# The gated layer of a fused cross-attention kernel: rounded weighing, split turned tiles and values, four key buffers

## The chip, the cores and the metric

The kernel runs on one NeuronCore of one Trainium2 chip. Five engines work side by side: TensorE (PE; its weight loads are PEld), VectorE (DVE), ScalarE (ACT), GpSimd (POOL) and SyncE (SP), which here only issues DMAs. The metric is the device time of one execution in microseconds; the median of the runs counts.

## The reference

Four cross-attention layers work on x (8 batches of 112 rows, 512 wide) against one context (8 batches of 375 rows, 512 wide). Two grouped layers of 32 heads and the fourth, which attends twice and ends in an MLP, are the same before and after. The change lies in the third, gated layer:

```python
a = _layer_norm(audio_kv, ln_gamma, ln_beta)                      # the context
Q = (hidden_states @ Wq.T).reshape(B, Tt, 16, 32).transpose(0, 2, 1, 3)   # Tt = 112
K = (a @ Wk.T).reshape(B, Ta, 16, 32).transpose(0, 2, 1, 3)               # Ta = 375
V = (a @ Wv.T).reshape(B, Ta, 16, 32).transpose(0, 2, 1, 3)
scores = jnp.einsum('bhtd,bhsd->bhts', Q, K) * 32 ** -0.5
attn = jax.nn.softmax(jnp.where(mask, scores, -inf), axis=-1)
out = jnp.einsum('bhts,bhsd->bhtd', attn, V)
out = out.transpose(0, 2, 1, 3).reshape(B, Tt, 512) @ Wo.T
return hidden_states + jnp.tanh(gate) * out
```

## The kernel before

Everything is 4-byte float. Where a product is to be fast and still exact enough, both operands are split: a high part, rounded to the type fp32r (a copy), and a low part, what the rounding left (a subtraction). A product is then low by high, high by low, high by high, three rounded matmuls in place of one of full floats. Names end in _h and _l.

The gated layer (`gated_attention`, tiles named mha_) takes its 8 batches of 16 heads as 128 slots on TensorE, the loop at the end of `tensor`. Slot H (s = H % 16 in batch n) holds

- the turn of head H (L1392): three transposes of its exponentials `probs` into bank T,
- the score of head H + 3 (L1385): one matmul over 96 rows, in which the three products of high and low parts lie above each other (the stacks `q_s` and `k_s`),
- the weighing of head H - 2 (L1406): three full-float matmuls of the turned tile `pt` (125 x 112 each) with the values `v_s`, into rows 32p of bank O, for p = H % 4,
- and fillings, matmuls that other heads need: queries (L1429), the next batch's keys (L1442) and values (L1456), the turned inverse sums (L1465) and the output product (L1475) of the batch before. The hand-written table `fillings(n)` gives the slot of each sixth part. Before, keys stand in slots 2 to 4 and 13 to 15, the output in 5 and 6, values in 7 to 12; slot 0 has a filling only in batches 1 and 2. Fillings use the banks A and E by turns, and the next user of a bank waits for the last reader of the one before (`take`).

For each head VectorE takes the maximum and the masked scores (`maximum`), ScalarE the exponential (`exp`, which also sums). `turned` copies T to `pt`, unsplit: ScalarE the even heads, VectorE the odd ones. The values are copied, unsplit, from A or E by ScalarE (L1279) or VectorE (L1550). Keys and queries are split by ScalarE and VectorE, stored to memory (L1174, L1167) and loaded back as stacks (L1186, L1188), four heads to one stack; `k_h` and `k_l` have two buffers each, the stacks four. All of this passes SP's one queue in program order. GpSimd splits the context of the next batch (L1230, L1232) once the last key and value product of this one has read it, and repeats the inverse sums (L1239). At a batch's end `spread_out` copies the turned inverse, `scale` multiplies O by it, and the output product, split, goes to X.

Every order is written out by hand, engine by engine; semaphores do the rest.

Of the kernel before, what the change touches and what calls it, by code (L numbers as in the profile page):

```python
# [1048 lines left out]
SLOTS2 = B * HEADS2  # L1049


def gated_attention(nc, a, scratch_norm, scratch_w, X, ident):

# [6 lines left out]
    with ExitStack() as ctx:  # L1060
# [6 lines left out]
        def sem(name):  # L1067
# [18 lines left out]
        pt = sb("pt", [KT, 4, 3, L])  # L1086
# [3 lines left out]
        spread = sb("spread", [P, 512])  # L1090
        inv_sum, o = spread[0:L].rearrange("l (h r) -> l h r", r=32), spread[:, 0:4 * L]
# [8 lines left out]
        q_stored, k_stored = ([sem(f"{n}_stored{u}") for u in range(2)] for n in "qk")  # L1100
        (w_hi, w_lo, gate_landed, gate_made, ctx_landed, ctx_hi, ctx_lo, mask_landed, mask_half, mask_made, h_turned, h_hi,
         h_lo, q_ready, q_hi, q_lo, k_ready, k_hi, k_lo, v_ready, v_even, v_odd, s_ready, max_ready, exp_done, pt_ready,
         pt_even, pt_odd, o_ready, recip_made, inverse, turned_inv, spread_made, scaled, o_hi, o_lo, out_ready, x_done) = (
# [3 lines left out]
                 "v_even", "v_odd", "s_ready", "max_ready", "exp_done", "pt_ready", "pt_even", "pt_odd", "o_ready",  # L1107
                 "recip_made", "inverse", "turned_inv", "spread_made", "scaled", "o_hi", "o_lo", "out_ready", "x_done"))
# [3 lines left out]
        def fillings(n):  # L1112
            of = []
            if n == 0:
                of += [("row", 4 + k, [k // 2]) for k in range(4)]
            if n in (1, 2):
                of.append(("query", 2 * n + 2, [0] * 6))
            if n >= 1:
                of.append(("inverse", n - 1, [1]))
            if n in (1, 2):  # L1120
                of.append(("query", 2 * n + 3, [1] * 6))
            if n + 1 < B:
                of += [("key", 4 * n + 4, [2, 2, 2, 2, 3, 3]), ("key", 4 * n + 5, [3, 3, 4, 4, 4, 4])]
            if n >= 1:
                of.append(("output", n - 1, [5, 5, 5, 6, 6, 6]))
            if n + 1 < B:
                of += [("value", 3 * n + 3 + t, [7 + 2 * t] * 3 + [8 + 2 * t] * 3) for t in range(3)]
                of += [("key", 4 * n + 6, [13, 13, 13, 13, 14, 14]), ("key", 4 * n + 7, [14, 14, 15, 15, 15, 15])]
            return of
# [5 lines left out]
        def bank(kind, k):  # L1135
            return AE[order.index((kind, k)) % 2]

# [9 lines left out]
        def _(sp):  # L1147
            def load_weights(k):
                for c in range(DC):
                    if k >= 2:  # L1150
                        sp.wait_ge(w_lo, 4 * (k - 2) + c + 1)
                    sp.dma_start(stage[:, k % 2, c], scratch_w[k, c * P:(c + 1) * P, :]).then_inc(w_landed[k % 2][c], 16)
# [18 lines left out]
            def store_keys(k):  # L1171
                sp.wait_ge(k_lo, k + 1)
                for part, src in enumerate((k_h, k_l, k_h)):
                    sp.dma_start(k_dram[k // 4, part, k % 4], src[:, k % 2].bitcast(F32)).then_inc(k_stored[k % 2], 16)  # L1174

            def load_stacks(k):

                n, t = k // 4, k % 4
                sp.wait_ge(k_stored[k % 2], 48 * (k // 2 + 1))
                for u in range(2):  # L1180
                    sp.wait_ge(q_stored[u], 96 * (n // 4 + 1))
                if n >= 1:
                    sp.wait_ge(s_ready, HEADS2 * (n - 1) + 4 * t + 4)
                for x in range(3):
                    rows = slice(32 * x, 32 * x + 32)
                    sp.dma_start(q_s[rows, t].bitcast(F32), q_dram[n, x, t].rearrange("(j d) l -> d j l", j=4))\  # L1186
                      .then_inc(qk_landed[t], 16)
                    sp.dma_start(k_s[rows, t].bitcast(F32), k_dram[n, x, t].rearrange("(j d) k -> d j k", j=4))\  # L1188
                      .then_inc(qk_landed[t], 16)
# [10 lines left out]
            for k in range(4):  # L1200
                store_keys(k)
                load_stacks(k)
            load_context(1)
            load_weights(3)
            for n in range(B):
                if n in (1, 2):
                    store_queries(2 * n + 2)
                    store_queries(2 * n + 3)
                if n + 1 < B:
                    load_mask(n + 1)  # L1210
                    store_keys(4 * n + 4)
                    load_stacks(4 * n + 4)
                    store_keys(4 * n + 5)
                    load_stacks(4 * n + 5)
                    if n + 2 < B:
                        load_context(n + 2)
                    store_keys(4 * n + 6)
                    load_stacks(4 * n + 6)
                    store_keys(4 * n + 7)
                    load_stacks(4 * n + 7)  # L1220

        @block.gpsimd
        def _(pool):
            def split_context(n):
                pool.wait_ge(ctx_landed, 16 * n + 16)
                if n >= 1:
                    pool.wait_ge(k_ready, 4 * n)
                    pool.wait_ge(v_ready, 3 * n)
                for c in range(DC):
                    pool.tensor_copy(ctx_h[:, c], ctx_raw[:, c]).then_inc(ctx_hi, 1)  # L1230
                    pool.wait_ge(ctx_hi, 4 * n + c + 1)
                    pool.tensor_tensor(ctx_l[:, c], ctx_raw[:, c], ctx_h[:, c], ALU.subtract).then_inc(ctx_lo, 1)  # L1232

            def repeat(n):
# [4 lines left out]
                pool.tensor_copy(inv_sum, recip[:].rearrange("l (h o) -> l h o", o=1).broadcast_to([L, HEADS2, 32]))\  # L1239
                    .then_inc(inverse, 1)  # L1240

            split_context(0)
            for n in range(B):
                if n >= 1:
                    repeat(n - 1)
                if n + 1 < B:
                    split_context(n + 1)
            repeat(B - 1)

        @block.scalar  # L1250
        def _(act):
            def piece(k, c):
                act.wait_ge(w_landed[k % 2][c], 16 * (k // 2) + 16)
# [13 lines left out]
            def key(k):  # L1267
                act.wait_ge(k_ready, k + 1)
                if k >= 2:
                    act.wait_ge(k_stored[k % 2], 48 * (k // 2))  # L1270
                act.activation(k_h[:, k % 2], bank("key", k)[:, 0:KEYS], ACT.Copy).then_inc(k_hi, 1)

            def value(k):

# [4 lines left out]
                act.activation(v_s[:, n % 2, t, :], bank("value", k)[0:KT, :], ACT.Copy).then_inc(v_even, 1)  # L1279
# [12 lines left out]
            def turned(H):  # L1292

                act.wait_ge(pt_ready, H + 1)
                if H >= 4:
                    act.wait_ge(o_ready, H - 3)
                act.activation(pt[:, H % 4], T[0][0:KT, 0:3 * L].rearrange("k (c l) -> k c l", c=3), ACT.Copy)\
                   .then_inc(pt_even, 1)

            def spread_out(n):  # L1300
                act.wait_ge(turned_inv, n + 1)
                act.activation(o, bank("inverse", n)[:, 0:4 * L], ACT.Copy).then_inc(spread_made, 1)

            def output(n):
# [3 lines left out]
                act.activation(o_h[:], o, ACT.Copy).then_inc(o_hi, 1)  # L1308

            def fill(n, s):  # L1310
# [4 lines left out]
                if n in (1, 2) and s in (1, 2):  # L1315
                    query(2 * n + 1 + s)
                if n >= 1:
                    if s == 0 and n < B:
                        key(4 * n + 3)
                    if s == 2:  # L1320
                        spread_out(n - 1)
                    if s == 3:
                        output(n - 1)
                if more:
                    if s == 4:
                        key(4 * n + 4)
                    if s == 5:
                        key(4 * n + 5)
                    if s == 9:
                        value(3 * n + 3)  # L1330
                    if s == 13:
                        value(3 * n + 5)
                    if s == 15:
                        key(4 * n + 6)
# [15 lines left out]
            value(0)  # L1350
            value(2)
# [10 lines left out]
            spread_out(B - 1)  # L1362
# [3 lines left out]
        def _(pe):  # L1366
# [10 lines left out]
            def score(H):  # L1377
# [7 lines left out]
                pe.matmul(Sb[H % 2][0:L, 0:KEYS], q_s[:, t, j, :], k_s[:, t, j, :], start=True, stop=True).then_inc(s_ready, 1)  # L1385

            def turn(H):
                pe.wait_ge(exp_done, H + 1)
                if H >= 2:
                    pe.wait_ge((pt_even, pt_odd)[H % 2], H // 2)  # L1390
# [56 lines left out]
            def values(k, part):  # L1447
                n, t = k // 3, k % 3
                if part == 0:
                    take("value", k, v_odd if t == 1 else v_even, n + 1 if t == 1 else 2 * n + t // 2 + 1)  # L1450
# [1377 lines left out]
```

## Time and profile before

| | |
|---|---|
| median of three runs | 3356.26 us (3352.48 to 3365.12) |
| profiled execution | 3358.97 us, span 3357.2 us |
| TensorE busy | 3058.0 us (91% of the span) |
| weight loads busy | 2773.6 us (83%) |
| VectorE, ScalarE, GpSimd busy | 1803.3, 1644.7, 978.2 us |

The profile is of one execution. Engines overlap, so the busy times don't add up to the span; what sets the time is read stage by stage, from what TensorE waits for. The gated layer's stage runs from 863 us to 1274.66, where the next layer's first product starts; its first slot starts at 910.20. Its batches are not equally long: 56.5 us for the first, 46.6 for the next two, 45.8, 45.8, 44.2 and 44.2, and 23.5 for the last, which has no keys and values to make. Matmuls are pipelined, so in the timeline what counts is from start to start, and the duration of one record goes beyond the next one's start.

### The profile page before, as it was taken

Reading aid. Unit: us, or ns where it says so; the run is one execution under the profiler, and the core shown is the slowest. Engines: PE = TensorE matmul, PEld = TensorE weight load, DVE = VectorE, ACT = ScalarE, POOL = GpSimd, SP = SyncE. Lnnn points to the kernel's source line nnn. Section 1 sums busy time; section 2 is a strip of 40 time slices with the busy share of each in tenths; the row PEclk is TensorE's granted clock in tenths of the full one; section 3 lists DMA queues with packets and bytes.
Section 4 is the critical chain, followed back from the end, with each engine's and each line's share of the span. In section 5 each row is a group of like instructions: output and inputs, shape, how many; then the busy total and the mean of one; then the engine's idle time right before and its main releaser. Section 6 shows DMA issues by size and latency. Waiting matters only on the chain. (4 is left out here: it accounts for less than half of the span.)

```text
span 3357.2 us, 50295 instructions
## 1 busy us (share of the span) xinstructions
PE 3058.0 (91%) x17668; PEld 2773.6 (83%) x17668; DVE 1803.3 (54%) x4321; ACT 1644.7 (49%) x4079; POOL 978.2 (29%) x791
## 2 busy tenths in 40 slices
PE   4579999999699997899999999989999999999699
PEld 4568988998577776789999989978899999899597
DVE  5368989888333345354545445463445455454531
ACT  2368878888333343344444444433444444444250
POOL 0123333332111103143443333430433433434200
PEclk7789999999899998899999999999999999999799
DMA  7633233321545446643434443446434334333111
GB/s 274 176 97 99 83 98 80 99 75 41 161 137 161 131 115 169 183 109 87 123 96 94 121 103 94 104 113 185 115 83 119 104 93 119 87 100 80 33 51 54
DMA packets 328580, 372.85 MB, mean 111 GB/s; under 512 B 197340, under 2 KB 248712, under 8 KB 328336
## 3 DMA queue, kind: packets, MB, share of 16 engines
q1 hardware_dynamic: 328336, 369.67, 40.2%
q8 instruction: 144, 2.36, 0.4%
q14 instruction: 100, 0.82, 0.1%
HBM read 277.54 MB, written 92.06 MB: 110 GB/s over the span
## 5 line engine op out<-in xcount | busy, mean ns | idle before, releaser
L2352 DVE TENSOR_TENSOR wide_pc_l<-wide_C,wide_pc_h 128x448 fp32r<-128x448 f32 x256 | 159.8, 625 | 366.5 <-ACT wide_pc_h L1998 366.3
L2138 PE MATMUL wide_A<-wide_ctx_h,wide_wk_l 128*128 128x376 f32 x1024 | 350.0, 342 | 4.6 <-DVE wide_wk_l L2313 4.6
L2138 PE MATMUL wide_A<-wide_ctx_l,wide_wk_h 128*128 128x376 f32 x1024 | 346.6, 338 | 0.0
L2138 PE MATMUL wide_A<-wide_ctx_h,wide_wk_h 128*128 128x376 f32 x1024 | 345.6, 338 | 0.0
L2326 DVE SCALAR_TENSOR_TENSOR wide_k_l<-wide_A,wide_vecs,wide_k_h 128x375 fp32r<-128x375 f32 x256 | 155.5, 607 | 336.7 <-ACT wide_k_h L1967 336.5
L872 DVE CUSTOM_DVE_ANT_0 gqa_probs<-gqa_S,gqa_mask 112x375 f32<-112x375 f32 x512 | 278.7, 545 | 93.2 <-PE gqa_S L708 90.5
L585 ACT ACTIVATE gqa_probs<-gqa_probs,gqa_neg_max 112x375 f32<-112x375 f32 x512 | 310.1, 606 | 17.0 <-DVE gqa_neg_max L872 17.0
L2124 PE MATMUL wide_C<-wide_pt_h,wide_nat_l 125*128 125x448 f32 x768 | 286.1, 373 | 30.1 <-DVE wide_pc_l L2352 27.4
L1967 ACT ACTIVATE wide_k_h<-wide_A,wide_vecs 128x375 fp32r<-128x375 f32 x256 | 146.9, 574 | 316.5 <-PE wide_A L2138 314.3
L716 PE MATMUL gqa_T<-ident,gqa_probs 112*125 112x112 f32 x1536 | 260.6, 279 | 41.2 <-ACT gqa_probs L585 24.0
L716 PEld LDWEIGHTS gqa_T<-ident,gqa_probs 112*125 112x125 f32 x1536 | 232.5, 191 | 78.0 <-ACT gqa_probs L585 43.1
L1910 POOL CAST wide_ctx_h<-wide_ctx_raw 128x1504 fp32r<-128x1504 f32 x64 | 92.3, 1443 | 678.7 <-PE wide_A L2138 678.7
L2124 PE MATMUL wide_C<-wide_pt_h,wide_nat_h 125*128 125x448 f32 x768 | 283.7, 369 | 0.0
L2124 PE MATMUL wide_C<-wide_pt_l,wide_nat_h 125*128 125x448 f32 x768 | 282.3, 368 | 0.0
L1982 ACT ACTIVATE wide_probs<-wide_S,wide_neg_max 112x376 f32<-112x376 f32 x256 | 146.3, 572 | 277.3 <-DVE wide_neg_max L2337 277.3
L574 ACT ACTIVATE gqa_pt_h<-gqa_T 125x336 fp32r<-125x336 f32 x512 | 230.8, 451 | 102.3 <-PE gqa_T L716 100.5
L879 DVE TENSOR_TENSOR gqa_pt_l<-gqa_T,gqa_pt_h 125x336 fp32r<-125x336 f32 x512 | 257.5, 503 | 1.4 <-ACT gqa_pt_h L574 1.4
L1920 POOL TENSOR_TENSOR wide_nat_l<-wide_nat_raw,wide_nat_h 125x1536 fp32r<-125x1536 f32 x64 | 230.9, 3608 | 5.1
L1918 POOL CAST wide_nat_h<-wide_nat_raw 125x1536 fp32r<-125x1536 f32 x64 | 94.9, 1483 | 441.4 <-PE wide_C L2124 435.4
L1912 POOL TENSOR_TENSOR wide_ctx_l<-wide_ctx_raw,wide_ctx_h 128x1504 fp32r<-128x1504 f32 x64 | 221.5, 3460 | 5.1
L708 PE MATMUL gqa_S<-gqa_k_s,gqa_q_s 128*112 128x376 f32 x512 | 210.9, 412 | 10.7 <-DMA gqa_k_s<-gqa_keys 10.2
L1987 ACT ACTIVATE wide_probs<-wide_probs,wide_inv_sum 112x376 f32<-112x376 f32 x256 | 154.9, 605 | 132.5 <-DVE wide_inv_sum L2342 132.5
(385 smaller groups left out, 8130.9 us busy)
## 6 DMA issues: line engine op xcount, KB each, us to landing
wide_ctx_raw<-ctx_transposed SPq DMA_DIRECT2D x64, 752.0 KB, 4.5
wide_nat_raw<-in_ctx SPq DMA_DIRECT2D x64, 750.0 KB
wide_q<-wide_queries SPq DMA_DIRECT2D x64, 448.0 KB, 13.3
mha_k_s<-mha_keys SPq DMA_DIRECT2D x96, 188.0 KB, 3.1
wide_queries<-wide_pt_h SPq DMA_DIRECT2D x64, 224.0 KB, 2.9
wide_queries<-wide_pt_l SPq DMA_DIRECT2D x64, 224.0 KB, 3.5
wide_o<-wide_appended SPq DMA_DIRECT2D x64, 224.0 KB, 6.2
gqa_ctx_raw<-ctx_transposed SPq DMA_DIRECT2D x16, 752.0 KB, 4.4
```

Source lines behind the costliest of these rows:

```text
L574: act.activation(pt_h[:, Q % 2, :, j * L:(j + 1) * L], T[H % 2][0:KT, 0:3 * L].rearrange("k (c l) -> k c l", c=3), ACT.Copy).then_inc(pt_h ...
L585: act.activation(p, p, ACT.Exp, bias=neg_max[:, h:h + 1], scale=-1.0, accum_out=row_sum[:, h:h + 1]).then_inc(exp_done, 1)
L708: pe.matmul(Sb[H % 2][0:L, 0:KEYS], q_s[:, kv // 2, kv % 2, g, :], k_s[:, kv // 2, :], start=True, stop=True)\
L716: last = pe.transpose(T[H % 2][0:KT, c * L:(c + 1) * L], probs[:, H % PROBS, c * KT:(c + 1) * KT], ident[0:L, 0:L])
L872: vec.tensor_tensor_reduce(probs[:, H % PROBS, :], Sb[H % 2][0:L, 0:S], mask[:, n % 2, :], -1.0, FLT_MAX, ALU.add, ALU.min, neg_max[:, h:h ...
L879: vec.tensor_tensor(pt_l[:, Q % 2, :, cols], T[H % 2][0:KT, 0:3 * L].rearrange("k (c l) -> k c l", c=3), pt_h[:, Q % 2, :, cols], ALU.subt ...
L1912: pool.tensor_tensor(ctx_l[:], ctx_raw[:], ctx_h[:], ALU.subtract).then_inc(ctx_lo, 1)
L1920: pool.tensor_tensor(nat_l[:], nat_raw[:], nat_h[:], ALU.subtract).then_inc(nat_lo, 1)
L2124: last = pe.matmul(out, l, r, start=k == 0, stop=k == len(terms) - 1)
L2138: last = pe.matmul(A[t % 2][:, 0:KEYS], l[:, c, cols], r[:, c, :], start=c == 0 and k == 0, stop=c == DC - 1 and k == 2)
L2326: vec.scalar_tensor_tensor(k_l[:, t, 0:S], A[t % 2][:, 0:S], vecs[:, n // LAYER, c:c + 1], k_h[:, t, 0:S], ALU.add, ALU.subtract).then_inc ...
L2352: vec.tensor_tensor(w_pc_l[:, c, :, cols], C[c % 2][:, 0:4 * L].rearrange("p (j l) -> p j l", j=4), w_pc_h[:, c, :, cols], ALU.subtract).t ...
```

## The change

Weighing. The turned tile and the values are split. ScalarE copies `pt_h` for every head, VectorE subtracts `pt_l` for every head (three buffers, `PTS`); ScalarE copies every value tile `v_h`, VectorE subtracts `v_l`. A weighing is nine rounded matmuls (L1415) in place of three of full floats, all into rows 0 to 31 of O, whose two banks hold four heads each. VectorE copies a bank to the rows 32q of `o` once its four heads are done (`copy_out`). As the heads now lie in another order of rows, `repeat` writes the inverse sums in that order, and the output's weights are loaded with their rows permuted, 16 DMAs in place of 4. `scale` reads the turned inverse straight from its bank; ScalarE's copy of it (`spread_out`) is gone.

Buffers. Keys have four buffers, two of them in the half of `stage` that the weights no longer need; the stacks have two.

Order. Keys stand in slots 2 to 7, values in 8 to 13, the output in 14 and 15 (in the last batch 8 to 10); in batches 1 and 2 one query product lies across slots 0 and 1, the other in slot 15. SP issues the context of batch 1 after two stack loads; the other stores and loads move along. GpSimd splits the context of batch 1 at once and, in batch n, that of batch n + 2, the repeat ahead of the last quarter. A key product waits for half of the context at a time.

The diff, cut:

```diff
-        q_s = sb("q_s", [96, 4, 4, L], F32R)
-        k_s = sb("k_s", [96, 4, 4, KEYS], F32R)
-        v_s = sb("v_s", [KT, 2, 3, D])
+        q_s = sb("q_s", [96, 2, 4, L], F32R)
+        k_s = sb("k_s", [96, 2, 4, KEYS], F32R)
+        v_h, v_l = (sb(n, [KT, 2, 3, D], F32R) for n in ("v_h", "v_l"))
...
-        pt = sb("pt", [KT, 4, 3, L])
+        pt_h, pt_l = (sb(n, [KT, PTS, 3, L], F32R) for n in ("pt_h", "pt_l"))
...
-        spread = sb("spread", [P, 512])
+        spread = sb("spread", [L, 512])
+        o = sb("o", [P, 4 * L])
...
+        OUTPUT_SLOTS = [14, 14, 14, 14, 15, 15]
...
+                for t in range(4):
+                    of.append(("key", 4 * n + 4 + t, [2 + (6 * t + part) // 4 for part in range(6)]))
+                for t in range(3):
+                    of.append(("value", 3 * n + 3 + t, [8 + (6 * t + part) // 3 for part in range(6)]))
+            if n >= 1:
+                of.append(("output", n - 1, OUTPUT_SLOTS if n + 1 < B else [8, 8, 9, 9, 10, 10]))
...
+        def key_high(t):
+
+            return k_h[:, t] if t < 2 else stage[:, 0, t - 2, 0:KEYS].bitcast(F32R)
+
+        def key_low(t):
+            return k_l[:, t] if t < 2 else stage[:, 0, t, 0:KEYS].bitcast(F32R)
...
+                    if k == 3:
+                        for q in range(4):
+                            r = (4 * q + c) * 32
+                            sp.dma_start(stage[32 * q:32 * q + 32, 1, c], scratch_w[k, r:r + 32, :]).then_inc(w_landed[1][c], 16)
+                    else:
+                        sp.dma_start(stage[:, k % 2, c], scratch_w[k, c * P:(c + 1) * P, :]).then_inc(w_landed[k % 2][c], 16)
...
+                for part, src in enumerate((key_high(k % 4), key_low(k % 4), key_high(k % 4))):
+                    sp.dma_start(k_dram[k // 4, part, k % 4], src.bitcast(F32)).then_inc(k_stored[k % 4], 16)
...
-                if n >= 1:
-                    sp.wait_ge(s_ready, HEADS2 * (n - 1) + 4 * t + 4)
+                if k >= 2:
+                    sp.wait_ge(s_ready, 4 * k - 4)
...
-                load_stacks(k)
+                if k < 2:
+                    load_stacks(k)
             load_context(1)
             for n in range(B):
+                if n in (2, 3):
+                    store_queries(2 * n + 1)
                 if n in (1, 2):
                     store_queries(2 * n + 2)
-                    store_queries(2 * n + 3)
+                load_stacks(4 * n + 2)
                 if n + 1 < B:
                     load_mask(n + 1)
                     store_keys(4 * n + 4)
-                    load_stacks(4 * n + 4)
-                    store_keys(4 * n + 5)
-                    load_stacks(4 * n + 5)
+                load_stacks(4 * n + 3)
+                if n + 1 < B:
+                    for t in range(1, 4):
+                        store_keys(4 * n + 4 + t)
                     if n + 2 < B:
                         load_context(n + 2)
-                    store_keys(4 * n + 6)
-                    load_stacks(4 * n + 6)
-                    store_keys(4 * n + 7)
-                    load_stacks(4 * n + 7)
+                    load_stacks(4 * n + 4)
+                    load_stacks(4 * n + 5)
...
-            split_context(0)
+            for c in range(DC):
+                split_context(0, c)
+            for c in range(DC):
+                split_context(1, c)
             for n in range(B):
-                if n >= 1:
-                    repeat(n - 1)
-                if n + 1 < B:
-                    split_context(n + 1)
-            repeat(B - 1)
+                for c in range(3):
+                    if n + 2 < B:
+                        split_context(n + 2, c)
+                repeat(n)
+                if n + 2 < B:
+                    split_context(n + 2, 3)
...
+                if k == 2:
+                    act.wait_ge(w_lo, 12)
+                if k >= 4:
+                    act.wait_ge(k_stored[k % 4], 48 * (k // 4))
...
-                act.activation(v_s[:, n % 2, t, :], bank("value", k)[0:KT, :], ACT.Copy).then_inc(v_even, 1)
+                act.activation(v_h[:, n % 2, t, :], bank("value", k)[0:KT, :], ACT.Copy).then_inc(v_hi, 1)
...
+                if H >= PTS:
+                    act.wait_ge(o_ready, H - PTS + 1)
+                act.activation(pt_h[:, H % PTS], T[H % 2][0:KT, 0:3 * L].rearrange("k (c l) -> k c l", c=3), ACT.Copy)\
+                   .then_inc(pt_hi, 1)
...
+                    exp(H + 1)
+                    turned(H)
                     fill(n, s)
-                    exp(H + 1)
-                    if H % 2 == 0:
-                        turned(H)
...
-                n, h = H // HEADS2, H % HEADS2
-                g, p = h // 4, h % 4
-                pe.wait_ge((pt_even, pt_odd)[H % 2], H // 2 + 1)
+                n, h, j = H // HEADS2, H % HEADS2, H % 4
+                pe.wait_ge(pt_lo, H + 1)
                 if h == 0:
-                    pe.wait_ge(v_even, 2 * n + 2)
-                    pe.wait_ge(v_odd, n + 1)
-                    if n >= 2:
-                        pe.wait_ge(scaled, n - 1)
-                for c in range(3):
-                    last = pe.matmul(O[n % 2][32 * p:32 * p + 32, g * L:(g + 1) * L], v_s[:, n % 2, c, 32 * h:32 * h + 32],
-                                     pt[:, H % 4, c, :], start=c == 0, stop=c == 2)
+                    pe.wait_ge(v_lo, 3 * n + 3)
+                if j == 0 and H >= 8:
+                    pe.wait_ge(o_copied, H // 4 - 1)
+                terms = [(v, p, c) for v, p in ((v_l, pt_h), (v_h, pt_l), (v_h, pt_h)) for c in range(3)]
+                for k, (v, p, c) in enumerate(terms):
+                    last = pe.matmul(O[H // 4 % 2][0:32, j * L:(j + 1) * L], v[:, n % 2, c, 32 * h:32 * h + 32], p[:, H % PTS, c, :],
+                                     start=k == 0, stop=k == 8)
                 last.then_inc(o_ready, 1)
...
-                    pe.wait_ge(ctx_lo, 4 * n + 4)
+                if part < 2:
+                    pe.wait_ge(ctx_lo, 4 * n + 2 * part + 2)
...
+                vec.tensor_tensor(key_low(k % 4), bank("key", k)[:, 0:KEYS], key_high(k % 4), ALU.subtract).then_inc(k_lo, 1)
...
+                vec.tensor_tensor(v_l[:, n % 2, t, :], bank("value", k)[0:KT, :], v_h[:, n % 2, t, :], ALU.subtract)\
+                   .then_inc(v_lo, 1)
...
+                vec.wait_ge(pt_hi, H + 1)
+                vec.tensor_tensor(pt_l[:, H % PTS], T[H % 2][0:KT, 0:3 * L].rearrange("k (c l) -> k c l", c=3), pt_h[:, H % PTS],
+                                  ALU.subtract).then_inc(pt_lo, 1)
+
+            def copy_out(k):
+
+                n, q = k // 4, k % 4
+                vec.wait_ge(o_ready, 4 * k + 4)
+                if q == 0 and n >= 1:
+                    vec.wait_ge(o_lo, n)
+                vec.tensor_copy(o[32 * q:32 * q + 32, :], O[k % 2][0:32, 0:4 * L]).then_inc(o_copied, 1)
...
-                vec.wait_ge(spread_made, n + 1)
-                vec.wait_ge(o_ready, HEADS2 * n + HEADS2)
-                vec.tensor_tensor(o, O[n % 2][:, 0:4 * L], o, ALU.mult).then_inc(scaled, 1)
+                vec.wait_ge(turned_inv, n + 1)
+                vec.wait_ge(o_copied, 4 * n + 4)
+                vec.tensor_tensor(o[:], bank("inverse", n)[:, 0:4 * L], o[:], ALU.mult).then_inc(scaled, 1)
...
+                if H >= 5 and s % 4 == 2:
+                    copy_out(H // 4 - 1)
...
-                    if H % 2 == 0 and H >= 2:
+                    if H >= 1:
                         turned(H - 1)
```

At the start of the stage, SP before (its third key store with a stack load behind it, then, after a fourth such pair, the context of batch 1 and the output's weights; mha_keys and mha_queries lie in memory):

```order
L1174 DMA mha_keys<-mha_k_h 128x376
L1174 DMA mha_keys<-mha_k_l 128x376
...
L1186 DMA mha_q_s<-mha_queries 32x4x112
L1188 DMA mha_k_s<-mha_keys 32x4x376
...
L1157 DMA mha_ctx_raw<-ctx_norm_transposed 128x1504
L1152 DMA mha_stage<-gated_weights_transposed 128x512 x4
```

The same place after, from the end of the second stack load on:

```order
L1203 DMA mha_q_s<-mha_queries 32x4x112
L1205 DMA mha_k_s<-mha_keys 32x4x376
L1191 DMA mha_keys<-mha_stage 128x376 x6
L1174 DMA mha_ctx_raw<-ctx_norm_transposed 128x1504
L1167 DMA mha_stage<-gated_weights_transposed 32x512 x16
L1203 DMA mha_q_s<-mha_queries 32x4x112
L1205 DMA mha_k_s<-mha_keys 32x4x376
```

The third and fourth keys are stored together, and the context moves ahead of their stack loads.

TensorE at the end of batch 1, before, slots 12 to 15 and the next slot (wv, wk, wo: weights of values, keys and output):

```order
L1456 MATMUL mha_A<-mha_wv_h,mha_ctx_h 125x512 x4
...
L1442 MATMUL mha_E<-mha_ctx_h,mha_wk_l 128x376 x4
L1442 MATMUL mha_E<-mha_ctx_l,mha_wk_h 128x376 x4
...
L1442 MATMUL mha_A<-mha_ctx_l,mha_wk_h 128x376 x4
L1442 MATMUL mha_A<-mha_ctx_h,mha_wk_h 128x376 x4
L1392 MATMUL mha_T<-ident,mha_probs 125x112 x3
L1385 MATMUL mha_S<-mha_k_s,mha_q_s 112x376
L1406 MATMUL mha_O<-mha_pt,mha_v_s 32x112 x3
```

TensorE after, slots 13 and 14 of the same batch:

```order
L1466 MATMUL mha_A<-mha_wv_l,mha_ctx_h 125x512 x2
L1466 MATMUL mha_A<-mha_wv_h,mha_ctx_h 125x512 x4
L1402 MATMUL mha_T<-ident,mha_probs 125x112 x3
L1395 MATMUL mha_S<-mha_k_s,mha_q_s 112x376
L1415 MATMUL mha_O<-mha_pt_h,mha_v_l 32x112 x3
L1415 MATMUL mha_O<-mha_pt_l,mha_v_h 32x112 x3
L1415 MATMUL mha_O<-mha_pt_h,mha_v_h 32x112 x3
L1485 MATMUL mha_E<-mha_wo_h,mha_o_l 112x512 x4
L1485 MATMUL mha_E<-mha_wo_l,mha_o_h 112x512 x4
```

The context's last reader was a key product in slot 15, and is a value product in slot 13; a weighing is three matmuls before and nine after.

## Rows read from the trace of the kernel before

**Rows 1.** Windows, batches 3 and 5; start:end, length, busy (x), PEclk, DMA share, GB/s

```profile
1059.90:1105.70 45.80, 43.39 (x263) 34.97 (x262) 17.37 (x51) 16.87 (x48) 6.77 (x9) 0.96 0.49 141
1151.40:1195.70 44.30, 41.89 (x263) 33.80 (x262) 17.37 (x51) 16.86 (x48) 6.77 (x9) 1.00 0.49 140
```

**Rows 2.** Waits from 909 to 1265: waiter <- releaser: us, times, longest

```profile
PE mha_E L1442 <- POOL mha_ctx_l L1232: 19.7, 3, 14.8
PE mha_A L1442 <- POOL mha_ctx_l L1232: 4.8, 2, 2.4
```

**Rows 3.** Timeline of TensorE, start: start, us, engine, line, operation [idle before <-releaser]

```profile
901.31 2.07 PE L1456 MATMUL mha_E<-mha_wv_h,mha_ctx_l 128*125 128x512 f32 x4 [4.19 <-DVE mha_k_l L1542]
...
914.20 0.76 PE L1406 MATMUL mha_O<-mha_pt,mha_v_s 125*32 125x112 f32 x6
...
929.81 1.59 PE L1442 MATMUL mha_E<-mha_ctx_h,mha_wk_l 128*128 128x376 f32 x4 [14.85 <-POOL mha_ctx_l L1232]
```

**Rows 4.** Timeline of TensorE, batch 3, from slot 2 on

```profile
1063.08 0.49 PE L1392 MATMUL mha_T<-ident,mha_probs 112*125 112x112 f32 x3
...
1066.85 0.94 PE L1442 MATMUL mha_E<-mha_ctx_h,mha_wk_l 128*128 128x376 f32 x4 [2.41 <-POOL mha_ctx_l L1232]
...
1072.59 0.48 PE L1392 MATMUL mha_T<-ident,mha_probs 112*125 112x112 f32 x3
...
1074.66 0.84 PE L1442 MATMUL mha_A<-mha_ctx_h,mha_wk_h 128*128 128x376 f32 x4
1075.34 0.48 PE L1392 MATMUL mha_T<-ident,mha_probs 112*125 112x112 f32 x3
```

**Rows 5.** Timeline of TensorE, batch 3, slot 0, which has no filling

```profile
1059.94 0.48 PE L1392 MATMUL mha_T<-ident,mha_probs 112*125 112x112 f32 x3
...
1060.53 0.76 PE L1406 MATMUL mha_O<-mha_pt,mha_v_s 125*32 125x112 f32 x6
1061.27 0.58 PE L1392 MATMUL mha_T<-ident,mha_probs 112*125 112x112 f32 x3
```

**Rows 6.** Line 1406: records, ns min/median/max, first and last start, form

```profile
L1406 PE MATMUL mha_O<-mha_pt,mha_v_s x768: 259/259/396, 914.2 to 1265.0; 125*32 125x112 f32 x192
```

**Rows 7.** Timeline: weight loads of a weighing; short rounded matmuls of the grouped layers

```profile
1013.92 0.14 PEld L1406 LDWEIGHTS mha_O<-mha_pt,mha_v_s 125*32 125x32 f32 x2 [0.18 <-issue]
...
137.23 0.60 PE L755 MATMUL gqa_E<-gqa_wv_h,gqa_ctx_h 128*125 128x128 f32 x4
137.66 0.60 PE L755 MATMUL gqa_E<-gqa_wv_h,gqa_ctx_l 128*125 128x128 f32 x4
```

**Rows 8.** Timeline of SP's queue and GpSimd at the stage's start

```profile
900.12 0.32 SPq L1186 DMA_DIRECT2D mha_q_s<-mha_queries  x1
...
902.86 0.43 SPq L1174 DMA_DIRECT2D mha_keys<-mha_k_h  x1
...
917.13 0.43 SPq L1157 DMA_DIRECT2D mha_ctx_raw<-ctx_norm_transposed  x1
...
923.62 0.50 POOL L1230 CAST mha_ctx_h<-mha_ctx_raw 128x376 fp32r<-128x376 f32 x1 [43.24 <-DMA mha_ctx_raw<-ctx_norm_transposed]
```

**Rows 9.** DMA issues of the layer: count, KB each, median us from issue to landing

```profile
mha_k_s<-mha_keys SPq DMA_DIRECT2D x96, 188.0 KB, 3.1
mha_ctx_raw<-ctx_norm_transposed SPq DMA_DIRECT2D x8, 752.0 KB, 5.9
```

**Rows 10.** The page's groups, the grouped layers: count | busy, mean ns | idle, releaser

```profile
L872 DVE CUSTOM_DVE_ANT_0 gqa_probs<-gqa_S,gqa_mask 112x375 f32<-112x375 f32 x512 | 278.7, 545 | 93.2 <-PE gqa_S L708 90.5
...
L574 ACT ACTIVATE gqa_pt_h<-gqa_T 125x336 fp32r<-125x336 f32 x512 | 230.8, 451 | 102.3 <-PE gqa_T L716 100.5
L879 DVE TENSOR_TENSOR gqa_pt_l<-gqa_T,gqa_pt_h 125x336 fp32r<-125x336 f32 x512 | 257.5, 503 | 1.4 <-ACT gqa_pt_h L574 1.4
```

**Rows 11.** Groups by line, from 863 to 1275: the copies of the values

```profile
L1279 ACT ACTIVATE mha_v_s<-mha_E 125x512 f32<-125x512 f32 x8 | 4.8, 598 | 16.0 <-PE mha_E L1456 16.0
L1550 DVE COPY mha_v_s<-mha_E 125x512 f32<-125x512 f32 x4 | 2.8, 692 | 9.3 <-PE mha_E L1456 9.3
```

More of the change, by code:

```diff
@@ L1099, in gated_attention @@
         qk_landed = [sem(f"qk_landed{t}") for t in range(4)]
[L1100 removed]
+        q_stored = [sem(f"q_stored{u}") for u in range(2)]
+        k_stored = [sem(f"k_stored{t}") for t in range(4)]
         (w_hi, w_lo, gate_landed, gate_made, ctx_landed, ctx_hi, ctx_lo, mask_landed, mask_half, mask_made, h_turned, h_hi,
[L1102 to L1103 removed]
+         h_lo, q_ready, q_hi, q_lo, k_ready, k_hi, k_lo, v_ready, v_hi, v_lo, s_ready, max_ready, exp_done, pt_ready,
+         pt_hi, pt_lo, o_ready, o_copied, recip_made, inverse, turned_inv, scaled, o_hi, o_lo, out_ready, x_done) = (
              sem(n) for n in (
@@ L1116, in fillings @@
             if n in (1, 2):
-                of.append(("query", 2 * n + 2, [0] * 6))
+                of.append(("query", 2 * n + 2, [0] * 4 + [1] * 2))
             if n >= 1:
                 of.append(("inverse", n - 1, [1]))
-            if n in (1, 2):
-                of.append(("query", 2 * n + 3, [1] * 6))
-            if n + 1 < B:
-                of += [("key", 4 * n + 4, [2, 2, 2, 2, 3, 3]), ("key", 4 * n + 5, [3, 3, 4, 4, 4, 4])]
-            if n >= 1:
[L1125 to L1128, printed above, removed]
+            if n + 1 < B:
[5 more added lines that the diff above has]
+                of.append(("output", n - 1, OUTPUT_SLOTS if n + 1 < B else [8, 8, 9, 9, 10, 10]))
+            if n in (1, 2):
+                of.append(("query", 2 * n + 3, [15] * 6))
             return of
@@ L1314, in fill @@
                     row(2 * s + 3)
[L1315 to L1323, printed above, removed]
-                if more:
[L1325 to L1334, printed above, removed]
+                if n in (1, 2) and s == 1:
+                    query(2 * n + 2)
+                if n in (2, 3) and s == 0:
+                    query(2 * n + 1)
+                if n >= 1 and s == 3:
+                    output(n - 1)
+                if more:
+                    for t in range(4):
+                        if s == 2 + (6 * t + 5) // 4:
+                            key(4 * n + 4 + t)
+                    for t in range(3):
+                        if s == 9 + 2 * t:
+                            value(3 * n + 3 + t)
                 if n == 0 and 10 <= s < 14:
@@ L1349, in _ @@
                 key(k)
-            value(0)
-            value(2)
+            for k in range(3):
+                value(k)
             act.wait_ge(gate_landed, 16)
@@ L1384, in score @@
                     pe.wait_ge(max_ready, H - 1)
-                pe.matmul(Sb[H % 2][0:L, 0:KEYS], q_s[:, t, j, :], k_s[:, t, j, :], start=True, stop=True).then_inc(s_ready, 1)
+                pe.matmul(Sb[H % 2][0:L, 0:KEYS], q_s[:, t % 2, j, :], k_s[:, t % 2, j, :], start=True, stop=True).then_inc(s_ready, 1)
             def turn(H):
@@ L1449, in values @@
                 if part == 0:
-                    take("value", k, v_odd if t == 1 else v_even, n + 1 if t == 1 else 2 * n + t // 2 + 1)
+                    take("value", k, v_lo, k + 1)
                     pe.wait_ge(w_lo, 12)
@@ L1461, in spread_inv @@
             def spread_inv(n):
-                to = take("inverse", n, spread_made, n + 1)
+                to = take("inverse", n, scaled, n + 1)
                 pe.wait_ge(inverse, n + 1)
@@ L1646, in _ @@
                 key(k)
-            value(1)
+            for k in range(3):
+                value(k)
             maximum(0)
@@ L1658, in _ @@
             n = B - 1
+            copy_out(4 * n + 3)
             scale(n)
```

97 lines of the change are left out of this document (38 added, 59 removed).

## The prediction

> **What bounds the kernel now.** I read four views of the gated layer's stage. The table of stretches comes first [rows 1]: in a steady batch TensorE is busy nearly all the time (41.89 of 44.30 us), VectorE 17.4 us, ScalarE 16.9, GpSimd 6.8. So TensorE sets this stage, and time comes off only where it works less or waits less. The waits come second [rows 2]: it waits 24.5 us for GpSimd's low part of the context, five times, the longest 14.8. Third, TensorE's order of time at both places, once at the start [rows 3] and once in each of batches 3 to 6 [rows 4]. Fourth, a bare slot, turn, score and weighing with nothing behind them [rows 5]: it starts at 1059.94, the weighing at 1060.53, the next slot at 1061.27. More than half of its 1.33 us is the weighing.
>
> **The change, part by part.**
>
> *Weighing.* Before, one head is three 4-byte float products, which the trace holds as six records, 0.76 us in all [rows 5]. The last takes 0.26 [rows 6], so the six start within 0.50; less 0.02 for the first weights that is five steps of 96 ns. A record passes its 112 columns twice (2 x 112 / 2.4 GHz = 93 ns). After, nine rounded products stand there, 32 columns of weights and 112 columns each. No row has this form. One pass is 47 ns, half a record 48. Rounded products with 376 columns start every 170 ns (four from 1074.66 to 1075.34 [rows 4]), 8% above their columns, which would make 50. The weights don't set it: two loads of 32 columns stand 28 ns apart (0.14 us for two of 0.11) [rows 7]. The other end is the shortest rounded product in the trace, 128 columns: four start in 0.44 us, 109 ns each [rows 7]; but its weights have 125 columns, and 125 / 32 x 28 = 109 is what these loads alone take. I take 50, since the narrow load leaves room for it, and keep 48 and 109 as ends. Gain per head 6 x 96 - 9 x 50 = 126 ns, over 127 heads **16.0 us**; at 48 ns 18.3, at 109 a loss of 51.4. The array tile stays 32 columns wide, so the 0.18 us that the weight load idles before each weighing [rows 7] stays.
>
> *Start of the stage.* Before, TensorE stops at 914.96 and gets its next key product at 929.81 [rows 3]: SP issues the context of batch 1 at 917.13, after four pairs of key store and stack load, each load waiting for its store to land; GpSimd starts on it at 923.62 [rows 8], and 6.2 us later TensorE goes on. After, only two pairs stand ahead. SP ends the second stack load at 902.86 as before (six DMAs from 900.12, 0.46 us each [rows 8]), issues six stores, 2.8 us, and the context at 905.7, 11.4 us sooner. It lands 5.9 us later [rows 9], at 911.6, or 912.2 with the delay of before; GpSimd needs 1.5 us for each of four parts and is done at 918.2. A key product's first part now needs half the context and fits in ahead, 0.35 us, so TensorE resumes in effect at 917.8 in place of 929.8: **12.0 us**. What would be late next is TensorE's own arrival. With four key buffers the second value product doesn't wait 4.19 us at 901.31 [rows 3] (its bank waited for a key copy, and that for a store), and TensorE is at the key product by 910. So this stall, too, goes under the context's cover, and I don't count it again. The slow products behind the idle time come in both.
>
> *GpSimd's waits in batches 3 to 6.* Before, the last key product stands in a batch's last slot, and only then may GpSimd split the next context, while TensorE is at the first key product two short slots later: 2.41 us idle [rows 4]. After, keys stand in slots 2 to 7 and values in 8 to 13, so the split may begin two slots sooner. From the end of slot 13 to the key product in slot 2 TensorE has five times turn, score and weighing (5 x 1.25), twelve output products (2.8) and the turned inverse (0.45): 9.5 us. GpSimd needs 6.2 and 0.6 for its copy. At the end of batch 0, without output, it is 8.6 us with the query product and still enough. Four waits of 2.4 us go ([rows 2] less the longest), and in batches 3 and 4 the slow clock behind them (granted 0.96 there, 1.00 in batch 5, which is 1.5 us shorter [rows 1]): slots 2 and 3 take 9.51 us from 1063.08 to 1072.59, a clean one 2.75 [rows 4], so 4.0 goes in each. 2 x 4.0 + 2 x 2.5 = **13.0 us**.
>
> *What is added elsewhere.* ScalarE now copies every turned tile (451 ns) and VectorE subtracts every one (503 ns); the layer before has both shapes, beside a maximum of 545 [rows 10]. A slot of VectorE, 1.05 us, fits into 2.6 with fillings and into 1.25 without. But VectorE now waits inside a slot: a value product ends with slot 9, 11 or 13, ScalarE copies it (0.60), VectorE subtracts (0.69 by its copy [rows 11]), then come a maximum and the subtraction that the turn of the next slot needs: 0.2 + 0.6 + 0.7 + 0.6 + 0.5 = 2.6 us, just a slot. I give 0.1 us for two of them in seven batches, 1.4. In batch 2 the query product in slot 0 takes a bank that VectorE frees only after a query part and an addition, some 1.7 us late; at the start of batch 3 it is 1.0. In batches 1 and 2 SP's query stores stand ahead of the stack load for slot 5: query ready 5.2 us into the batch, 1.2 for its copies, nine issues of 0.46, 3.1 to land [rows 9]: 13.6 against 13.5, so 1.0 for both. In the last batch VectorE has 16 x 1.05 + four copies of a weighed bank + 2.5 against 20: 0.9. Sum **6.0 us lost**. The two-buffer stacks are reloaded five slots ahead (11 us; 2.8 + 3.1 needed): nothing. The load of the output's weights in 16 pieces costs SP 7.4 us in place of 2, ahead of the stack for slot 5, which lands by 920 and is wanted at 927: nothing; without that cover 3. In the stage's tail a ScalarE copy goes and a VectorE copy comes beside TensorE's turning, but the last turned tile has a second step: nothing.
>
> *Sum.* 16.0 + 12.0 + 13.0 - 6.0 = 35.0 us. The profiled execution took 3358.97 us, 2.7 above the median of the runs: 3324 by its own time, 3321 by the median. I say **3322**.
>
> *A rule against it.* Several matmuls in a row closer than 96 ns are in no row here, so 50 ns is not shown. The Trainium skill (TensorE: Matmul & The Clock Gate, "Wait — 56ns, not 53.3ns?") says that with hardware decode off the sequencer spends about 62 ns on each matmul and becomes the bound for shorter ones. By that rule nine products would take 558 ns, an estimate from that page, and a head would gain 18 ns; this trace doesn't decide it.
>
> **Rivals.**
> 1. *A floor for each product.* Issue, not columns, spaces nine short products, somewhere between 50 and 80 ns; at 62 the weighing gives 2.3 us, the sum is 21.3, and it ends at 3335. For it: 18 instructions in 450 ns are denser than any stretch shown. Against: loads 28 ns apart.
> 2. *The new splits are late in most slots.* 28 key and 21 value splits stand in VectorE's queue ahead of the subtraction that a turn waits for. If each holds TensorE by one such subtraction and its signal, 0.6 us, 29 us go: 3350. For it: value slots have no slack. Against: the same sum leaves key slots 0.2 us.
> 3. *Rounded products in the narrow tile are slow* (the slower side). At 109 ns [rows 7] the weighing costs 51.4 us more, the sum is -32.4, 3389. It decides from 80 ns on, where 127 heads lose the 19 us that the rest gives. Against: the 109 goes with 125-column weights.
> 4. *The start doesn't come sooner.* If the context lands no earlier behind six key stores in the same queue, 12 us stay: 3333. Against: its 5.9 us is also behind other loads.
>
> **How the numbers follow.** My forecast has 0.72, its own range 3311 to 3333 (48 to 57 ns, 3 to 10 us lost). Rival 1 has 0.10, rival 2 0.08, rivals 3 and 4 0.05 each. A measurement tells about 0.5% from no change: faster is below 3339.5, slower above 3373. The forecast and rivals 1 and 4 are faster, 0.87; rival 2 the same, 0.08; rival 3 slower, 0.05. The range goes from 3310 past rival 1 towards rival 2, to 3345.
>
> **What would show it.** In the changed profile: nine products of a head starting 48 to 52 ns apart (at 62 or 109 a rival holds); one wait of TensorE for GpSimd, at the start, ending near 918; batch 3's first turn near 1045 in place of 1059.94; filled slots of 2.63 and bare ones of 1.25 us. Waits of TensorE for the low part of the turned tile above 0.5 us in most value slots would show rival 2; one for a stack load, that I mis-sized SP. A gated stage less than 25 us shorter makes the forecast wrong.

## The result, and the profile after

The changed kernel takes 3299.07 us (median of three, 3296.67 to 3311.98) against 3356.26, a ratio of 0.9837 (0.9813 to 0.986): 55 us faster by the ratio (47 to 63), where 34 were forecast, and below the range. The profiled execution is the slowest of the three, 3311.98 us, 47 below that of before. All of it is in the gated stage: from its first product to the next layer's first, 417.2 us before (863.47 to 1280.67) and 367.9 after (864.77 to 1232.70), 49.3 less. (The 1274.66 named ahead as the next layer's first product is its first instruction on GpSimd; TensorE's first product there starts at 1280.67.)

A bare slot of the changed kernel, slot 0 of batch 4 [rows 5]; start, us, engine, line, operation:

```profile
1085.07 0.48 PE L1402 MATMUL mha_T<-ident,mha_probs 112*125 112x112 f32 x3
...
1085.56 0.32 PE L1415 MATMUL mha_O<-mha_pt_h,mha_v_l 125*32 125x112 f32 x3
1085.72 0.32 PE L1415 MATMUL mha_O<-mha_pt_l,mha_v_h 125*32 125x112 f32 x3
1085.88 0.32 PE L1415 MATMUL mha_O<-mha_pt_h,mha_v_h 125*32 125x112 f32 x3
1086.03 0.32 PE L1402 MATMUL mha_T<-ident,mha_probs 112*125 112x112 f32 x1
```

It takes 0.96 us, 0.37 less than before; the forecast was 1.25. The products stand 0.16 / 3 = 53 ns apart, as forecast. But the weighing starts 0.49 us behind the turn, not 0.59, and the next turn starts 0.15 us behind the start of the last three products, as if it were one more of them. The weight loads at the same place [rows 7]:

```profile
1085.29 0.18 PEld L1395 LDWEIGHTS mha_S<-mha_k_s,mha_q_s 96*112 96x112 f32 x1
1085.39 0.33 PEld L1415 LDWEIGHTS mha_O<-mha_pt_h,mha_v_l 125*32 125x32 f32 x3
```

No idle time stands ahead of the weighing: its first load starts while the score still loads. Batches 3 and 5, in the table of stretches [rows 1]:

```profile
1047.16:1085.07 37.91, 36.90 (x309) 32.55 (x308) 23.79 (x66) 21.14 (x57) 4.24 (x6) 1.00 0.65 181
...
1121.49:1158.02 36.53, 36.53 (x310) 32.49 (x309) 23.50 (x66) 20.68 (x56) 6.38 (x10) 1.00 0.62 170
```

They are 7.9 and 7.8 us shorter, the granted clock is 1.00 in both, and in batch 5 TensorE waits for nothing. What it waits for in the whole loop [rows 2]:

```profile
PE mha_E L1452 <- POOL mha_ctx_l L1251: 4.4, 2, 2.3
PE mha_T L1402 <- DVE mha_pt_l L1582: 4.3, 5, 2.3
PE mha_S L1395 <- DMA mha_k_s<-mha_keys: 2.4, 2, 1.2
...
PE mha_E L1438 <- DVE X L1612: 1.7, 1, 1.7
```

The 24.5 us for GpSimd are 4.4, both at the start. The new waits, for the low part of the turned tile, for a stack and for the added output, are few. The start itself, in the timelines of SP, GpSimd and TensorE [rows 3, 8]:

```profile
905.63 3.42 SPq L1191 DMA_DIRECT2D mha_keys<-mha_stage  x6
909.09 0.48 SPq L1174 DMA_DIRECT2D mha_ctx_raw<-ctx_norm_transposed  x1
...
913.99 0.50 POOL L1249 CAST mha_ctx_h<-mha_ctx_raw 128x376 fp32r<-128x376 f32 x1 [31.30 <-DMA mha_ctx_raw<-ctx_norm_transposed]
...
917.20 0.57 PE L1452 MATMUL mha_E<-mha_ctx_h,mha_wk_l 128*128 128x376 f32 x2 [2.04 <-POOL mha_ctx_l L1251]
...
920.11 1.00 PE L1452 MATMUL mha_E<-mha_ctx_h,mha_wk_l 128*128 128x376 f32 x2 [2.33 <-POOL mha_ctx_l L1251]
```

TensorE resumes at 917.20 and 920.11, for 917.8 forecast and 929.81 before.

The longest of the new waits, in slot 14 of batch 0, in TensorE's timeline:

```profile
954.49 0.55 PE L1402 MATMUL mha_T<-ident,mha_probs 112*125 112x112 f32 x3 [2.35 <-DVE mha_pt_l L1582]
```

and the first slot of batch 1 behind it, in the table of stretches:

```profile
956.14:958.60 2.46, 2.46 (x15) 2.27 (x16) 1.82 (x7) 1.21 (x5) 2.23 (x4) 0.50 0.00 0
958.60:961.14 2.54, 2.54 (x8) 2.25 (x7) 0.00 (x0) 0.00 (x0) 0.00 (x0) 0.50 0.01 3
```

After 2.4 of 3.5 us idle, that whole slot runs at a granted clock of 0.50 (1.2 GHz) and takes 5.00 us. In the repeat (e0_after_again), behind a slot 14 of the same length, its mean clock is 0.60 and it takes 4.27.

### The profile page after: what moved, and what is told of

Read it like the earlier page. It is cut to its first block and busy times, and to the rows that moved or that the text cites. A ratio compares the mean times of both kernels' runs of the same rounds, so it can differ in the third digit from the quotient of the medians.

```text
span 3310.2 us, 51277 instructions
## 1 busy us (share of the span) xinstructions
PE 3017.2 (91%) x18052; PEld 2764.3 (84%) x18052; DVE 1862.4 (56%) x4433; ACT 1675.2 (51%) x4143; POOL 973.7 (29%) x791
```

## The experiments

**What emptied TensorE around a weighing: type, rows or width.** e1_float_rows0 makes the weighing full-float again, and leaves all else as changed:

```diff
-        pt_h, pt_l = (sb(n, [KT, PTS, 3, L], F32R) for n in ("pt_h", "pt_l"))
+        pt_h, pt_l = (sb(n, [KT, PTS, 3, L], dt) for n, dt in (("pt_h", F32), ("pt_l", F32R)))
...
-                terms = [(v, p, c) for v, p in ((v_l, pt_h), (v_h, pt_l), (v_h, pt_h)) for c in range(3)]
+                terms = [(v_h, pt_h, c) for c in range(3)]
```

(and so for `v_h`). 

> The changed kernel, but a weighing is three full-float products again (unsplit turned tile and values; the low parts are still made and not used), into rows 0 to 31 as in the changed kernel. Theory 'type': a full-float product empties TensorE before and behind itself, whatever rows it writes. Then the weighing starts 0.33 us after the score in place of 0.24, the next matmul 0.19 to 0.23 after the last record in place of 0.05, six records stand 0.10 apart; a bare slot is 1.32 us in place of 0.96, a filled one 2.75 in place of 2.40, and the time is about 3340 us (3330 to 3350). Rival 'rows': the gaps belonged to writing rows 32p of the bank. Then they stay away (0.24 and 0.05), a slot grows by 0.10 to 0.13 only, and the time is about 3313.

3345.85 us, ratio 0.9956 (0.9937 to 0.9975). Its slot 0 of batch 4:

```profile
1100.82 0.48 PE L1402 MATMUL mha_T<-ident,mha_probs 112*125 112x112 f32 x3
...
1101.40 0.76 PE L1415 MATMUL mha_O<-mha_pt_h,mha_v_h 125*32 125x112 f32 x6
1102.09 0.36 PE L1402 MATMUL mha_T<-ident,mha_probs 112*125 112x112 f32 x1
```

The 0.58 us ahead is that of before (0.59 [rows 5]), and so is the 0.69 from the weighing to the next turn (the medians below; the slot in [rows 5] has 0.74); filled slots are 2.75 again. The rows written are not the cause. Two more kernels widen the weights, with full floats and with rounded products:

```diff
-                    last = pe.matmul(O[H // 4 % 2][0:32, j * L:(j + 1) * L], v[:, n % 2, c, 32 * h:32 * h + 32], p[:, H % PTS, c, :],
+                    last = pe.matmul(O[H // 4 % 2][0:128, j * L:(j + 1) * L], v[:, n % 2, c, 128 * (h // 4):128 * (h // 4) + 128], p[:, H % PTS, c, :],
```

> As e1_float_rows0, but the weights are 128 columns wide (the values of all four heads of a group), so that the whole array is used and no 32-column tile; three quarters of what is written isn't needed, and what VectorE copies is right for one head of four, so the output is not the reference's. Theory 'type': the gaps of e1_float_rows0 stay (0.33 and 0.19 to 0.23). Rival 'narrow and full-float together': a 32-column tile with full floats is what empties the engine; then the gaps go to 0.24 and 0.05 or less, and a slot is 0.25 to 0.3 us shorter than in e1_float_rows0.

> The changed kernel with nine rounded products whose weights are 128 columns wide (all four heads of a group; the output is not the reference's, as in e3_float_wide). If the width of the weights spaces short rounded products, as the four records 109 ns apart in the grouped layers suggested, the nine start 105 to 110 ns apart in place of 52, a bare slot grows by 0.5 us, and the time is about 3360. If the columns that pass do it, they stay 50 to 55 apart and the time stays at 3300. If a narrow tile costs a switch even between rounded products, the gaps (0.24 less the score's own 0.17, and 0.05) shrink.

One run each: 3311.94 and 3353.78 us. Slot 0 of batch 4 of e3_float_wide:

```profile
1089.05 0.48 PE L1402 MATMUL mha_T<-ident,mha_probs 112*125 112x112 f32 x3
...
1089.54 0.82 PE L1415 MATMUL mha_O<-mha_pt_h,mha_v_h 125*128 125x112 f32 x6
1090.20 0.27 PE L1402 MATMUL mha_T<-ident,mha_probs 112*125 112x112 f32 x1
```

and of e4_rounded_wide:

```profile
1100.60 0.48 PE L1402 MATMUL mha_T<-ident,mha_probs 112*125 112x112 f32 x3
...
1101.10 0.44 PE L1415 MATMUL mha_O<-mha_pt_h,mha_v_l 125*128 125x112 f32 x3
1101.37 0.50 PE L1415 MATMUL mha_O<-mha_pt_l,mha_v_h 125*128 125x112 f32 x3
1101.71 0.50 PE L1415 MATMUL mha_O<-mha_pt_h,mha_v_h 125*128 125x112 f32 x3
1102.04 0.32 PE L1402 MATMUL mha_T<-ident,mha_probs 112*125 112x112 f32 x1
```

The four forms side by side, medians over the weighings that the traces separate (the last three heads stand as one block), ns from start to start; 'from one to the next' is the mean step within a weighing, and a full-float product is two records:

| weighing | score to first | from one to the next | last to what follows |
|---|---|---|---|
| full-float, 32 columns (before, e1) | 335 | 101 | 189 |
| full-float, 128 columns (e3) | 243 | 109 | 44 |
| rounded, 32 columns (after) | 243 | 53 | 52 |
| rounded, 128 columns (e4) | 243 | 104 | 112 |

Theory 'type' falls with e3, and 'rows' with e1: only full floats in a 32-column tile stand apart from their neighbours, by 92 ns ahead and 88 behind (189 less the 101 of the last record itself). Width by itself sets the spacing of rounded products: 104 ns with 128 columns of weights, 53 with 32. Why the two together cost this time, no run shows. Rounded products into rows 32 and up were not tried.

**The start alone.** e5_context_early is the kernel before with one edit:

```diff
                 load_stacks(k)
-            load_context(1)
+                if k == 1:
+                    load_context(1)
```

> The kernel before, with one edit: SP issues the context of batch 1 after two stack loads in place of four. The prediction's start term alone: TensorE's first key product behind slot 2 starts near 919 in place of 929.81, and the time is 10 to 12 us shorter, 3345. Rival 'the loads are in each other's way': the context lands later than 5.9 us behind its issue or the stack loads behind it become the wait, and less than 6 us go.

3340.74 us, ratio 0.9944 (0.9924 to 0.9963), 19 us; 17.8 in the stage. GpSimd starts at 906.89, and TensorE meets the first key product at 913.12 without a wait:

```profile
906.89 0.50 POOL L1231 CAST mha_ctx_h<-mha_ctx_raw 128x376 fp32r<-128x376 f32 x1 [28.79 <-DMA mha_ctx_raw<-ctx_norm_transposed]
...
913.12 0.92 PE L1443 MATMUL mha_E<-mha_ctx_h,mha_wk_l 128*128 128x376 f32 x4
```

More than 12 went, since the slow products behind the wait went too (slots 2 and 3 took 18.85 and 3.92 us, now 2.81 and 2.75).

**What the changed kernel still loses.** Five edited versions of it and itself once more. e6_pieces_early moves the output weights' splits, in ScalarE's and VectorE's `fill`:

```diff
-                if n == 0 and 10 <= s < 14:
-                    piece(3, s - 10)
+                if n == 0 and 4 <= s < 8:
+                    piece(3, s - 4)
```

> The changed kernel with one edit: the four splits of the output's weights (ScalarE copies, VectorE subtracts) stand in slots 4 to 7 of batch 0 in place of 10 to 13, where value splits stand too. Theory: these splits are what makes the turns of batch 0's slots 12, 14 and 15 late (3.12, 3.48 and 1.65 us in place of 2.55, 0.96 and 0.96), and the idle time there is what lowers the granted clock at the start of batch 1 (slot 0 5.00, slot 1 2.93 in place of about 2.6 and 2.2). Then 3.8 us go in batch 0 and 3 in batch 1, the time is 6 to 7 us shorter than the changed kernel's. Rival: they only make slots 4 to 7 late instead (2.40 to 3.0), and less than 3 us go.

3301.39 us, ratio 0.9826 (0.9811 to 0.9841), beside 0.9856 for the repeat, whose median is 9 us longer. But the 127 slots from the first turn to the last take 305.4 us in the profile, against 306.3 in the first profile of the changed kernel and 307.6 in the repeat: a gain of 1 to 2 us, and the rival's way. The rest of the 9 us isn't in the slots. Batch 0 takes 48.97 us (48.12, and 49.04 in the repeat): slots 12 and 14 fell to 2.55, slots 5 and 8 grew to 2.96. Slot 14 isn't 0.96, since the last value's split also stands ahead of a turn.

> The changed kernel with one edit: SP issues the context of batch 1 ahead of the six key stores behind the second stack load, not after them. Theory: the six issues (3.4 us in the changed kernel's trace) are what still holds TensorE in slot 2 of batch 0; the context is issued near 905.6 in place of 909.1, the waits for GpSimd's low part (4.4 us) and the slow products behind them go (slots 2 and 3 took 8.13 and 3.76, clean ones take 2.40), and the time is about 7 us shorter. Rival: GpSimd or the load is late anyway, and under 3 us go.

3303.36 us, 0.9826 (0.9811 to 0.9841). The context is issued 3 us sooner against the first turn (903.32 and 905.25; in the changed kernel 909.09 and 908.02), but GpSimd starts 7.1 us behind the issue in place of 4.9:

```profile
903.32 0.44 SPq L1174 DMA_DIRECT2D mha_ctx_raw<-ctx_norm_transposed  x1
903.80 4.16 SPq L1191 DMA_DIRECT2D mha_keys<-mha_stage  x6
...
910.40 0.50 POOL L1250 CAST mha_ctx_h<-mha_ctx_raw 128x376 fp32r<-128x376 f32 x1 [29.96 <-DMA mha_ctx_raw<-ctx_norm_transposed]
```

Slots 2 and 3 take 12.6 us (11.9, and 13.7 in the repeat), all slots 305.9: the rival held.

> Both edits of e6_pieces_early and e7_context_first, and two more: SP issues the third stack load of a batch ahead of the query stores, and VectorE adds the output ahead of the query split in slot 0. The two are to take away the 1.2 us that TensorE waits for a stack in slot 5 of batches 1 and 2, and part of the 1.7 us that it waits for the sum in batch 2. If the added losses that the prediction put at 6 us are what these places show, 7 + 6.5 + 3.5 = 17 us go, about 3283 us. Rival: the waits hide one another, and under 8 us go.

3297.35 us, 0.9811 (0.9792 to 0.9831). The slots take 299.0 us in place of 306.3. The two new edits worked (slot 5 of batches 1 and 2 is 2.39, slot 0 of batch 2 2.65 in place of 4.51); the other two gave what they gave alone. That is 7 to 9 us in the slots, not the 17 expected: the added losses were not all in these places.

> The changed kernel once more, beside the three edits of it on the same chip: 3296 to 3303 us, batches 1 and 2 about 46 and 45 us, 3 to 6 36.5 to 38.

3310.77 us, ratio 0.9856 (0.9839 to 0.9873): slower than expected, with nearly the same slots (307.6 us; batches 1 and 2 44.6 and 46.6, 3 to 6 36.4 to 37.9).

e10_context_at_once puts `load_context(1)` ahead of the loop over `store_keys`. 

> e9_all with the context of batch 1 issued ahead of all key stores (its buffer is free since the first split), and the output weights' splits one in slot 4, two in slot 5, one in slot 7 of batch 0 (slots 5 and 8, behind a value's or an output's copy, grew to 2.96 us in e9_all). Theory: what still held TensorE in slot 2 was the load itself, 7.1 us from issue to GpSimd's start behind six stores in e7_context_first; now GpSimd is bound by the last value product that reads the old context, starts near the first turn in place of 5 us behind it, the two waits (5.1 us) and the slow products behind them go, slots 2 and 3 take 5 to 7 us in place of 12.4, and the time is 5 to 8 us below e9_all's 3297: about 3290, ratio to before 0.979. Rival: GpSimd's own 6 us of splits hold TensorE as long as the load did; then under 3 us go.

3299.07 us, 0.9814 (0.9787 to 0.9841), the slots 297.6: 1.4 us less than e9_all, no gain that counts, though not for the rival's reason. The waits for GpSimd are gone, and a new one has their place:

```profile
910.04 7.48 SPq L1167 DMA_DIRECT2D mha_stage<-gated_weights_transposed  x16
917.69 0.32 SPq L1203 DMA_DIRECT2D mha_q_s<-mha_queries  x1
...
923.99 0.66 PE L1396 MATMUL mha_S<-mha_k_s,mha_q_s 96*112 96x376 f32 x1 [3.88 <-DMA mha_k_s<-mha_keys]
```

The stack for slot 5 stands behind 16 loads of the output's weights, as the prediction had it ("without that cover 3").

> e10_context_at_once with the third stack load of batch 0 ahead of the 16 loads of the output's weights (7.5 us of SP's time), and the weights' four splits in slots 4, 5 and 7 of batch 1 in place of batch 0. Theory: the 16 loads in SP's one queue are the whole of the 3.9 us that the score in slot 5 of batch 0 waited, and of the slow products behind it (slot 5 8.28 us, slot 6 2.98); both go to 2.4, slot 8 from 2.96 to 2.4, slot 0 of batch 1 from 4.29 to 2.6, and the stage's slots take some 289 us in place of 297.6: ratio to before 0.979, about 3290 us. Rival: the load waits for its keys' landing as much as for the queue; then slot 5 keeps more than 2 us of wait.

3289.80 us, ratio 0.9797 (0.9777 to 0.9816), the lowest median, though its interval overlaps that of e9_all and of e10_context_at_once. Slots 5 and 6 of batch 0 are 2.40 and 2.38, and the slots take 293.6 us, 4.0 less than in e10_context_at_once (289 were expected). Slot 0 of batch 1 stays at 4.16, and that part of the expectation failed: TensorE still waits 1.43 us in slot 14 of batch 0, for the last value's split ahead of a turn, and the mean granted clock in that slot 0 is 0.62.

## Why the prediction was wrong

e1 is the change without the new weighing, so it parts the sum. Stage, batches and slots of the profiles, in us:

| term | predicted | measured | from |
|---|---|---|---|
| weighing | -16.0 | -34.0 | stage 401.9 in e1, 367.9 after |
| start | -12.0 | -10.7 | e1: to the first turn 46.7 to 42.1, slots 0 to 3 26.2 to 20.1 |
| batches 3 to 6 | -13.0 | -12.4 | e1: 179.9 to 167.5, their own losses in it |
| losses elsewhere | +6.0 | +7.8 | e1: batch 0 behind slot 3 +2.8, batches 1 and 2 +5.1, the last -0.1 |
| sum | -35.0 | -49.3 | stage -49.3 |

The step that failed is one sentence: "The array tile stays 32 columns wide, so the 0.18 us that the weight load idles before each weighing [rows 7] stays." The row was right and the reason wrong. I put the idle time down to the tile's width, which both kernels share; e3 and the changed kernel show that it needs the width and the full floats at once. What went with it is 92 + 88 ns for each of some 126 weighings, 22.7 us. The term that I did work out came out: the spacing gives (503 + 101) - (421 + 53) = 130 ns a head, 126 predicted. The two together, 310 ns over 126 heads, are 39 us; the stage shows 34 (35.5 against the repeat's 366.4), for where other waits set a slot's end a shorter weighing buys less: batches 3 to 6 are 315 ns a head shorter than in e1, the last batch 157. The run ratios give the same size: 0.9956 for e1 and 0.9837 after are 40 us apart.

The Trainium skill (TensorEngine Tiling (Array Packing), "Tiling Modes", "Key Properties") says that changing the tiling mode drains TensorE. That reads like the idle time of before. But rounded 32-column products between wide ones show none (52 ns behind the last, the spacing itself); here the measurement decides, and of the 32-column products in these runs only the full-float ones behave as the rule says. The Trainium skill (TensorE: Matmul & The Clock Gate, "Wait — 56ns, not 53.3ns?") gives about 62 ns for each matmul with hardware decode off. Products 53 ns apart are not held by that bound; how this chip decodes, no run shows.

Rival 1 (a floor near 62) and rival 3 (109) fall with the spacing of 53; e4's 104, with 128 columns of weights and the same 112 passing, speaks for the width of the weights behind the 109 too, as the prediction argued against rival 3. Rival 2 would have shown in value slots: in e1, with the splits, they take 2.77 as before. For the low part TensorE waits 3.0 us in all in e1 and 4.3 in the changed kernel, 2.8 of these at batch 0's end: rival 2's mechanism is there, but in few slots. Rival 4: the context did come sooner, at 913.99 to GpSimd in place of 923.62; it is 1.8 later than the 912.2 forecast, as SP came to the six store issues 2.8 us later (905.63 for 902.86; the stage itself starts 1.3 later in this profile) and spent 3.42 us on them in place of 2.8, while from the issue to GpSimd's start it took 4.9 in place of 6.5. Batches 1 and 2 lost 5.1 us in e1, where the prediction had 2.7 (1.7 for the sum in batch 2, 1.0 for the stacks) and some 0.4 for the splits. In the changed kernel the sum was 1.7 us late, as forecast; the stack for slot 5 was 1.2 late in each batch, not 1.0 in both, and slot 0 of batch 1 ran at 1.2 GHz behind the wait in batch 0's slot 14. The end of batch 0 lost 2.8, where the prediction had 0.2 for its value splits, and the last batch, put at 0.9, lost nothing in e1; that the losses came near 6 is partly chance.

## What to carry to other kernels

An idle row ahead of an operation has a cause that the row doesn't name. If a change touches two properties of that operation, ask which of them the idle time needs, and look for a row with only one of them before leaving it in the sum; if there is none, put it into the range. A transfer that is moved up in one queue makes what it passes late next: say which transfer then stands last.

## What was not expected of the hardware

A full-float matmul of 112 columns is two records, 101 to 109 ns each whether its weights are 32 or 128 columns wide, but only at 128 does it stand close to its rounded neighbours (44 ns behind the last record in place of 189). So three full-float products with four heads' weights at once, three quarters of them unused, took a slot of 2.54 us in e3 against 2.75 for the narrow ones in e1: for full floats, wider weights were cheaper here than narrow ones.
